# Vision-tower block on eight cores: second pair's first pixel group by chunks, variances' signals apart, new engine orders

**Profile.** The page is one execution under the profiler, slowest core; times in us unless marked ns, Lnnn a source line. Parts: engine busy times, 40 slices in busy tenths (PEclk is TensorE's granted clock), DMA queues, the critical chain, the costliest instruction groups (busy, mean ns, idle before and its releaser), DMA issues.

```text
span 116.9 us, 2141 instructions; the slowest of 8 cores (114.7 to 116.9 us)
## 1 busy us (share of the span) xinstructions
PE 108.7 (93%) x673; PEld 103.0 (88%) x673; DVE 98.4 (84%) x285; ACT 62.9 (54%) x153; POOL 32.6 (28%) x42
## 2 busy tenths in 40 slices
PE   6957999999999999999999999999999997999950
PEld 6617969999899999999999999998999997999950
DVE  0249859999999999978985999599999999995770
ACT  5123070386126004656566178999559999856500
POOL 6000200322952124450120030306063435435100
PEclk9998599999999999999999999999999999999999
DMA  3999999960000000100201000000000002103132
GB/s 101 224 279 303 306 320 302 318 226 2 3 0 0 0 6 1 45 11 1 48 11 51 4 0 0 6 0 0 0 0 0 0 8 72 69 14 123 69 119 87
DMA packets 5314, 9.13 MB, mean 78 GB/s; under 512 B 530, under 2 KB 3512, under 8 KB 5304
## 3 DMA queue, kind: packets, MB, share of 16 engines
q1 hardware_dynamic: 5304, 9.01, 24.8%
HBM read 7.40 MB, written 1.61 MB: 77 GB/s over the span
## 4 chain that ended last, share of the span: by engine, by line
PE 49%; DVE 31%; DMA 6%; issue 5%; POOL 4%; SPq 1%; ACT 1%; DVEq 0%; ACTq 0%
PE bank L827 12%; PE bank L828 11%; PE bank L829 11%; DMA first<-in_first 6%; PE bank L935 6%; PE bank L956 4%; DVE statY L665 3%; PE bank L851 3%; POOL rstd L557 2%; DVE xkL L282 2%; POOL rstd_shift L562 2%; DVE xk L748 2%; DVE ZL L282 1%; DVE pat2L L282 1%; DVE h2T L740 1%
## 5 line engine op out<-in xcount | busy, mean ns | idle before, releaser
L557 POOL TENSOR_TENSOR rstd<-var_epsX,minus_half 98x4 f32<-98x4 f32 x4 | 5.7, 1436 | 18.2 <-DVE var_epsX L687 18.2
L935 PE MATMUL bank<-hT,q 128*98 128x98 f32 (+1 forms) x64 | 9.8, 297 | 0.0
L956 PE MATMUL bank<-PT,ht 98*128 98x196 f32 (+1 forms) x64 | 9.7, 302 | 0.0
L956 PEld LDWEIGHTS bank<-PT,ht 98*128 98x128 f32 x64 | 9.4, 191 | 0.2 <-issue 0.2
L595 ACT ACTIVATE P<-P,neg_max 98x98 f32<-98x98 f32 (+1 forms) x16 | 6.5, 408 | 5.4 <-DVE neg_max L728 5.4
L562 POOL TENSOR_TENSOR rstd_shift<-var_epsY,minus_half 98x4 f32<-98x4 f32 x4 | 4.4, 1102 | 15.8 <-DVE var_epsY L687 15.8
L935 PEld LDWEIGHTS bank<-hT,q 128*98 128x98 f32 x64 | 8.2, 166 | 0.2
L827 PE MATMUL bank<-pat1H,WpH 128*128 128x392 f32 x16 | 6.1, 379 | 2.1 <-DVE pat1L L282 1.9
L458 ACT ACTIVATE x2t<-bank,rstd_shift 98x256 f32<-98x256 f32 x14 | 7.2, 590 | 0.1
L827 PE MATMUL bank<-xkH,w3H 128*128 128x392 f32 x16 | 5.7, 356 | 0.6 <-DVE xkL L282 0.6
L721 DVE CUSTOM_DVE_ANT_0 P<-bank,row_x,rstd 98x98 f32<-98x98 f32 (+1 forms) x16 | 5.4, 366 | 0.8 <-PE bank L937 0.8
(11 more groups left out here) (180 smaller groups left out, 371.3 us busy)
## 6 DMA issues: line engine op xcount, KB each, us to landing
pix<-in_x SPq DMA_DIRECT2D x6, 392.0 KB, 8.1
first<-in_first SPq DMA_DIRECT2D x6, 328.0 KB, 6.7
out<-gate SPq DMA_DIRECT2D x7, 196.0 KB, 1.9
first<-in_x SPq DMA_DIRECT2D x3, 392.0 KB, 6.6
row_x<-stored_line_x SPq DMA_DIRECT2D x3, 150.1 KB
qk<-in_attn_qk SPq DMA_DIRECT2D x1, 256.0 KB, 10.5
ov<-in_attn_ov SPq DMA_DIRECT2D x1, 256.0 KB, 10.6
first<-in_ffn_W_r SPq DMA_DIRECT2D x1, 256.0 KB, 6.6
```

Of the source, the lines that this page charges most:

```text
L557: pool.tensor_tensor(rstd[a][:], var_eps["X"][a][:], minus_half[:], ALU.pow).then_inc(rstd_x.sem(a), 1)
L935: pe.matmul(bank("S", a, i)[0:TT, query_block(h)], q[a % Q_RING][:, c, qs], hT[a][:, c, ks], start=c == 0, stop=False)
L956: mm = pe.matmul(bank("Z", a, m)[:, i * T + k * TT:(i + 1) * T], ht[a % HT_RING][:, 2 * i + k, e], PT[a % 2][:, i, key_block(k)], start=k ...
```

**Timings so far.**

- time, median of 3 runs: 118.78 us (118.57 to 119.15)
- profiled execution: time: 118.72 us
- profiled execution: span of the slowest core (core 5): 116.9 us
- spans of the other cores: 114.7 to 116.5 us
- mean granted TensorE clock, core 5 / the others: 0.984 / 0.993 to 1.000
- busy on core 5: PE, PEld: 108.7 us (93%), 103.0 us (88%)
- busy: DVE, ACT, POOL: 98.4 us (84%), 62.9 us (54%), 32.6 us (28%)
- chain that ended last, by engine: PE 49%, DVE 31%, DMA 6%, issue 5%, POOL 4%

**Task.**

```python
patches = x.reshape(n, c, 14, 16, 14, 16).transpose(0, 2, 4, 3, 5, 1).reshape(n, 196, 768)
h = einsum('npd,ed->npe', patches, W) + b + pos              # D = 256
u = layernorm(h)
s = einsum('bsd,de,bte->bst', u, qk, u) / 16, causal mask, softmax
h = h + einsum('bst,btd,de->bse', attn, u, ov)
y = layernorm(h); y_prev = y shifted by one token, zero first
xr = mu_r * y + (1 - mu_r) * y_prev
xk = mu_k * y + (1 - mu_k) * y_prev
out = h + sigmoid(xr @ W_r.T) * (square(relu(xk @ W_k.T)) @ W_v.T)
```

**Change tried.** The second pair's first pixel group (chunks 6 and 7 in the code) is loaded by two DMAs instead of one, split chunk by chunk (the high parts on ScalarE, the low parts on GpSimd and VectorE), and multiplied by a new function, embed_chunk, as each chunk is ready. The steps of the variances are signalled by two semaphores, gaps and squares, in place of one. The orders of all five engines, the PSUM banks and the share of work among the engines are made anew.

```diff
-    "pat_high": "vaavaaava", "pat_low": "vvvvgvvvv", "embed_T": "avaavvva", "ht_done": "vaavvvva", "q_done": "aavavvaa",
-    "p_normal": "vvavavvvavaaavvv", "pt_done": "vvaaaavvaaaaaaaa", "z_high": "avvaaaaa", "prev_r": "aaaavaaa",
+    "wp_low": "ggvvvv", "pat_high": "-aaaaavva", "pat_low": "-vvggvvgg", "last_gated": "vv", "embed_T": "vaaaaaaa",
+    "ht_done": "aaavaaaa", "q_done": "vvvvvaaa", "p_normal": "avaaavavvvaaavvv", "pt_done": "vvaaaaaaaaaaaavv",
...
-    "result_done": "ggvvgvvv", "ov_high": "v", "ov_low": "v", "added": "vv", "x_row_copied": "v", "x_line_copied": "ava",
+    "result_done": "ggvvvvv", "ov_high": "a", "ov_low": "g", "added": "gg", "x_row_copied": "a", "x_line_copied": "vaa",
...
         def first_high_part(eng, n):
             eng.wait_ge(first_came[n], 16)
+            if n >= PC:
+                for m in range(DC):
+                    eng.wait_ge(*embedded[m].done(0, 0))
-            copy(eng, pat[n // 2][0][:, n % 2, :], pix[n // 2][:, n % 2, :]).then_inc(first_high.sem(0, n), 1)
+            copy(eng, pat[n // 2 % PG][0][:, n % 2, :], pix[n // 2][:, n % 2, :]).then_inc(first_high.sem(0, n), 1)
...
+            def chunk_of_second(n):
+                sp.dma_start(pix[n // 2][:, n % 2, :], x[0, 0, :, n % 2, :]).then_inc(first_came[n], 16)
...
-            patches(1, 0); patches(1, 1); patches(1, 2); weight(0); weight(1); patches(2, 0); patches(2, 1); weight(2)
+            chunk_of_second(6); chunk_of_second(7); patches(1, 1); patches(1, 2); weight(0); weight(1); patches(2, 0)
...
-            wp_low_part(pool, 5); patches_low(pool, 2, 1); rstd_of_x(0); weight_low_part(pool, 0); weight_low_part(pool, 2)
+            wp_low_part(pool, 0); wp_low_part(pool, 1); first_low_part(pool, 6); chunk_sum(pool, 0); chunk_sum(pool, 1)
+            patches_low(pool, 2, 0); patches_low(pool, 2, 1); ov_low_part(pool); rstd_of_x(0); weight_low_part(pool, 3)
...
-            wp_high_part(act, 0); wp_high_part(act, 1); first_high_part(act, 2); wp_high_part(act, 3); first_high_part(act, 4)
-            embedding(act, 0, 0); patches_high(act, 1, 1); patches_high(act, 1, 2); patches_high(act, 2, 1)
+            wp_high_part(act, 3); first_high_part(act, 4); wp_high_part(act, 5); first_high_part(act, 6)
+            first_high_part(act, 7); embedding(act, 0, 1); patches_high(act, 1, 1); hidden_high(act, 0, 0)
...
-            def variance_square(a, v, parts):
+            def variance_square(a, v, gaps, squares):
                 mean_gap = mean_gaps[v][a]
-                dve.wait_ge(*parts.done(a, 0))
-                dve.scalar_tensor_tensor(mean_gap[:], mean_gap[:], 0.25, mean_gap[:], ALU.mult, ALU.mult).then_inc(parts.sem(a), 1)
+                dve.wait_ge(*gaps.done(a, 0))
+                dve.scalar_tensor_tensor(mean_gap[:], mean_gap[:], 0.25, mean_gap[:], ALU.mult, ALU.mult).then_inc(squares.sem(a), 1)
...
-            wp_low_part(dve, 4); first_low_part(dve, 4); wp_high_part(dve, 5); patches_high(dve, 1, 0); patches_low(dve, 1, 0)
-            hidden_high(dve, 0, 0); embedding(dve, 0, 1); hidden_low(dve, 0, 0); patches_low(dve, 1, 1)
+            columns_ready(); wp_high_part(dve, 0); wp_high_part(dve, 1); first_high_part(dve, 2); wp_high_part(dve, 2)
+            first_low_part(dve, 2); wp_low_part(dve, 2); first_high_part(dve, 3); first_low_part(dve, 3); wp_low_part(dve, 3)
+            wp_high_part(dve, 4); wp_low_part(dve, 4); first_low_part(dve, 4); wp_low_part(dve, 5); first_low_part(dve, 7)
+            embedding(dve, 0, 0); hidden_high(dve, 0, 1); patches_low(dve, 1, 1); hidden_low(dve, 0, 0); hidden_low(dve, 0, 1)
...
-            kk_low_part(dve, 3, 1); result(dve, 2, 1); gating(3, 0); result(dve, 3, 0); gating_last(0); result_last(0)
-            gating_last(1); result_last(1)
+            gating(2, 1); kk_low_part(dve, 3, 0); kk_low_part(dve, 3, 1); result(dve, 2, 1); gating(3, 0); result(dve, 3, 0)
+            gating_last(0); gating_last(1); result_last(0); result_last(1)
...
+            def embed_chunk(n, m, *free):
+                wait(pe, *free)
+                pe.wait_ge(*wp_low.done(0, n - PC))
+                pe.wait_ge(*first_low.done(0, n))
+                e = slice(m * 128, (m + 1) * 128)
+                mm = three_pass(bank("E", 1, m)[:, 0:PAIR], (WpH[:, n - PC, e], WpL[:, n - PC, e]),
+                                [part[:, n % 2, :] for part in pat[0]], n == PC, False)
+                if n == PC + 1:
+                    mm.then_inc(embedded[m].sem(1), 1)
...
-            embed(1, 0, 0); turn_h(0, 0); turn_h(0, 1); embed(1, 0, 1); embed(1, 1, 0); embed(1, 1, 1); embed(1, 2, 1)
+            embed_chunk(6, 0); embed_chunk(6, 1); turn_h(0, 0); turn_h(0, 1); embed_chunk(7, 0); embed_chunk(7, 1)
+            embed(1, 1, 0); embed(1, 1, 1); mean_columns(0); mean_columns(1); embed(1, 2, 1); embed(1, 2, 0); embed(2, 0, 1)
```

More of the change, by code:

```diff
@@ L202, in f32 @@
             return tile.bitcast(F32)
-        first_came = [sem(f"first_came{n}") for n in range(PC)]
+        first_came = [sem(f"first_came{n}") for n in range(PC + 2)]
         w_came = [sem(f"weight_came{n}") for n in range(5)]
@@ L218, in pix_came @@
             group = PG * a + g
-            return pix_in[ring(a, g)], 16 * len(range(PG, group + 1)[(group - PG) % RING::RING])
+            return pix_in[ring(a, g)], 16 * len(range(PG + 1, group + 1)[(group - PG - 1) % RING::RING])
         def came(sems, a, turned):
@@ L231, in block_kernel @@
         centred = [sem(f"centred{n}") for n in range(2)]
-        first_high, first_low = (Stage(sem, name, PC) for name in ("first_high", "first_low"))
+        first_high, first_low = (Stage(sem, name, PC + 3) for name in ("first_high", "first_low"))
         wp_high, wp_low = (Stage(sem, name, PC) for name in ("wp_high", "wp_low"))
@@ L250, in block_kernel @@
             4, "stats_x", "stats_y", "maxed", "exped", "p_normal", "pt_done")
-        parts_x, parts_y = Stage(sem, "parts_x", 3), Stage(sem, "parts_y", 5)
+        gaps_x, gaps_y = Stage(sem, "gaps_x", 2), Stage(sem, "gaps_y", 3)
+        squares_x, squares_y = Stage(sem, "squares_x", 1), Stage(sem, "squares_y", 2)
         x2_scaled, x2_done, prev_r, prev_k, mixed_r, mixed_k = stages(
@@ L508, in patches @@
                             sp.wait_ge(*embedded[m].done(0, f))
+                    elif (b, f) == (1, 0):
+                        wait(sp, *first_low.parts(0, PC, PC + 1))
                     else:
@@ L611, in _ @@
[L611 to L615, removed]
@@ new lines, in _ @@
+            patches_high(act, 1, 2); patches_high(act, 2, 0); patches_high(act, 2, 1); weight_high_part(act, 0)
+            patches_high(act, 2, 2); embedding(act, 1, 0); halve(act); ht_part(act, 0, 0); ht_part(act, 0, 1)
+            ov_high_part(act); weight_high_part(act, 2); weight_high_part(act, 3); embedding(act, 1, 1); embedding(act, 2, 0)
+            patches_high(act, 3, 2); embedding(act, 2, 1); row_of_x_copy(act, 0); ht_part(act, 1, 0); ht_part(act, 2, 0)
+            hidden_high(act, 1, 0); hidden_high(act, 1, 1); ht_part(act, 2, 1); embedding(act, 3, 0); embedding(act, 3, 1)
@@ new lines, in _ @@
+            line_of_x_copy(act, 2); exponential(0, 0); exponential(0, 1); exponential(0, 2); q_part(act, 2, 1)
+            hidden_high(act, 3, 0); exponential(0, 3); normal(act, 0, 0); hidden_high(act, 3, 1); normal(act, 0, 2)
+            normal(act, 0, 3); exponential(1, 0); exponential(1, 1); normal(act, 1, 0); exponential(1, 2); exponential(1, 3)
+            exponential(2, 0); normal(act, 1, 2); exponential(2, 1); pt_part(act, 0, 2); pt_part(act, 0, 3)
+            pt_part(act, 1, 0); pt_part(act, 1, 1); pt_part(act, 1, 2); ht_part(act, 3, 0); pt_part(act, 1, 3)
@@ new lines, in _ @@
+            q_part(act, 3, 0); ht_part(act, 3, 1); exponential(2, 2); z_high_part(act, 0, 1); exponential(2, 3)
+            line_of_x_copy(act, 3); normal(act, 2, 2); normal(act, 2, 3); z_high_part(act, 1, 1); q_part(act, 3, 1)
+            exponential(3, 0); exponential(3, 1); exponential(3, 2); exponential(3, 3); normal(act, 3, 0)
+            x2_tokens(act, 0, 2); x2_tokens(act, 0, 3); pt_part(act, 2, 0); pt_part(act, 2, 1); pt_part(act, 2, 2)
+            pt_part(act, 2, 3); pt_part(act, 3, 0); pt_part(act, 3, 1); previous_r(act, 0, 0); previous_k(act, 0, 0)
@@ new lines, in _ @@
+            previous_k(act, 0, 1); z_high_part(act, 2, 0); z_high_part(act, 2, 1); r_high_part(act, 0, 0)
+            k_high_part(act, 0, 0); previous_r(act, 0, 1); x2_tokens(act, 1, 0); x2_tokens(act, 1, 1); x2_tokens(act, 1, 2)
+            x2_tokens(act, 1, 3); k_high_part(act, 0, 1); r_high_part(act, 0, 1); z_high_part(act, 3, 0)
+            z_high_part(act, 3, 1); previous_k(act, 1, 0); previous_r(act, 1, 0); previous_r(act, 1, 1); previous_k(act, 1, 1)
+            relu(act, 0, 0); square(act, 0, 0); tanh(0, 0); kk_high_part(act, 0, 0); k_high_part(act, 1, 0)
@@ new lines, in _ @@
```

(88 more changed lines are left out.)

119 lines of the change are left out of this document (25 added, 94 removed), and 27 rows, old and new, of the table BANKS.

**Effect.** Change in run time: +1.2%.

The changed kernel takes 120.40 us (median) beside 118.81 us for the kernel before; the ratio is 1.0118 with a 95% interval of 1.0075 to 1.0161. It is slower, and outside the predicted range of 116.7 to 119.5 us. The medians in this document are over all executions and the ratios over the fast ones alone: of the changed kernel's four, one took 129.65 us with two cores at a granted clock of 0.826, and the others 119.91 to 120.45 us. A later run of the same kernel on another chip gave 1.0135 (1.0104 to 1.0167).

A forecast was written before the change was run, and what follows sets the result against it. The prediction took TensorE to bound the kernel. Its terms (0.2 to 0.4, 0.2 to 0.3 and 0.1 us) summed to about 0.7 us off, giving 118.1 us, with a range of 116.7 to 119.5 us.

The forecast's parts named there:

- TensorE bounds the kernel, and its matmuls stay as they are: From 10.7 to near 112.6 us TensorE shows almost no idle time; the change leaves number and shapes of matmuls alone.
- Work moved from VectorE to ScalarE and GpSimd gives about 0.3 us back in the middle: In the middle, the moved work gives perhaps 0.3 us back of TensorE's 0.48 us idle in 86 to 97 us.
- The chunked split saves about 0.4 us where TensorE's clock stays up: Second pair's first group, product wanted at 13.9 us on a core whose clock stays up: about 0.4 us saved.
- The turns to token rows come 0.2 us earlier: Turns to token rows: about 0.2 us earlier, as both embedding copies run side by side.
- the tail gives at most 0.1 us: At the end, the last addition keeps its amount of VectorE work and loses at most 0.1 us of waiting.
- The waits at the start stay, and the low clock behind them comes back on some core: TensorE's 1.91 us wait until 9.23 us stays, counted 0; the slow matmuls after it, 1.6 us, return on some core.
- The strongest way to the other side: Middle: GpSimd or ScalarE in TensorE's way, 0.3 us waits, one more low-clock stretch, 120 us; slower by over 0.5%: 0.23.

**Why the prediction was wrong.**

**The main cause.** The kernel got 1.2% slower (120.40 beside 118.81 us) because the new orders put GpSimd's low parts of pixels, 1.9 us each, at the same time as short operations of VectorE from SBUF to SBUF, on seven cores the scalings of a centred weight and of its mean. Those operations, 0.62 and 0.17 us alone, were held to 2.19 and 0.79 us on core 4. What stood behind them on VectorE was then later than TensorE needed it, and TensorE waited, 0.99 us for a low part of pixels and 0.62 us for the first pair's rstd (the factor of the layer norm). Two runs show it. With GpSimd's two low parts cut to 8 columns, the ratio to the kernel before was 0.9999. With the whole computation kept and only the scalings moved to ScalarE, it was 0.9969, where the changed kernel beside it had 1.0135.

**The part that the orders play.** The first of the two waits needed TensorE's new order too. The low part that TensorE waited for was done at 27.95 us on core 4 in both kernels; before, TensorE came to it at 28.37 us, and in its new order at 27.01 us. So the held operations used up the lead that the new order asked of VectorE: with the scalings on ScalarE that low part was done at 25.50 us, 1.42 us earlier than in the changed kernel beside it. For rstd the variance was done 2.75 us later than before (30.77 and 28.02 us). Of this 1.1 us is the holding of its last step beside another GpSimd instruction, and 1.6 us the other work that VectorE's new order puts between that low part and the variance. TensorE's new order was not run with the old orders of the other engines.

**TensorE bounds the kernel, and its matmuls stay as they are.** Right: its busy time was 108.7 us before and 108.9 us after. What I drew from it, that the new orders "can win only what the rows show as lost", is a bound on the gain, and says nothing of a loss; I treated the lack of idle time as if it were slack. It was the opposite. Before, the first rstd ended at 31.25 us on core 5 and TensorE used it at 31.31 us after only 0.1 us of idle time, and the chain of waits ran through it. In that order, any delay of VectorE ahead of it had to show.

**Work moved from VectorE to ScalarE and GpSimd gives about 0.3 us back in the middle.** This is the step that failed. Its narrow form came true: the 0.48 us of idle time at 86 to 97 us went to zero. But GpSimd is not a place beside VectorE. VectorE's busy time fell by 6.9 us, and yet within what was left 2.2 us at one spot (the scalings) and 1.1 us at another (the variance) were spent standing. The term of 0.3 us gained came with 1.6 us of waits that the sum had at nothing. The trace before already held the warning, and I hadn't read it as one. Here are VectorE's cast of a pixel group on core 5 of the kernel before at 20.48 us, with GpSimd idle, and at 30.83 us:

```profile
20.48 0.56 DVE L276 CAST pat0H<-first 128x784 fp32r<-128x784 f32 x1
...
30.83 3.34 DVE L276 CAST pat1H<-pix 128x784 fp32r<-128x784 f32 x1
```

and GpSimd's instructions at that time:

```profile
28.63 2.62 POOL L557 TENSOR_TENSOR rstd<-var_epsX,minus_half 98x4 f32<-98x4 f32 x1 [4.38 <-DVE var_epsX L687]
31.23 1.27 POOL L282 TENSOR_TENSOR w0L<-qk,w0H 128x512 fp32r<-128x512 f32 x1
32.46 1.28 POOL L282 TENSOR_TENSOR w2L<-first,w2H 128x512 fp32r<-128x512 f32 x1
```

The same cast took six times as long, and ended at 34.17 us, after GpSimd's last instruction had ended at 33.74 us. There it cost TensorE nothing, as nothing behind it was urgent. The change made the same thing happen where something was.

**The chunked split saves about 0.4 us where TensorE's clock stays up.** Right on the wait, wrong on the time. With that part alone in the kernel before, both chunks split on VectorE, the waits of 0.34 to 1.03 us for the second pair's first group, which three cores had, were gone, but other small waits of 0.25 to 0.51 us took their place on some cores, and the ratio was 1.0021 (0.9987 to 1.0056).

**The turns to token rows come 0.2 us earlier, and the tail gives at most 0.1 us.** The sign is right; the size of the first isn't shown. The products with the averaging matrix, at about 20 us, came 0.2 us earlier as the median of the cores, once the embedding matmuls that moved behind them (1.07 us) are counted in, but in a second trace of the same kernel it was 0.9 us. From the start of the last matmul to the end of the last addition it took 1.56 us before (core 5) and 1.31 us after (core 4), so the tail gave 0.25 us.

**The waits at the start stay, and the low clock behind them comes back on some core.** Right. On core 4 TensorE still waited 1.26 us until 9.55 us, now for a low part of the embedding weights. On core 3, behind waits of 1.58 and 0.56 us, the granted clock was 0.50 in 12 to 14 us, its lower level of 1.2 GHz. The slowest core of the trace, core 4, had none of it (1.000).

**The strongest way to the other side.** I gave it as GpSimd or ScalarE "in TensorE's way in the middle", with waits of 0.3 us and 120 us in all. That the total was near is luck: the low parts made by GpSimd were not what TensorE waited for, but what held up VectorE; the two waits were 0.99 and 0.62 us; and the further stretch of low clock that it counted did not come on core 4. I gave slower only 0.23, as I hadn't looked for operations of VectorE that take longer than their like.

**Where the 1.6 us sit.** From the averaging products to the last matmul 2.0 us were lost (93.4 us as the median of the cores, 91.4 us before, with the moved matmuls counted in): 1.6 us in the two waits, the other 0.4 us in gaps too short for the rows, which I haven't traced one by one. About 0.2 us at the start and 0.25 us in the tail came back. With the scalings on ScalarE the distance was 91.4 us, that of the kernel before, so the 0.4 us hang on the same cause.

**What to carry to other kernels.**

Before moving work from VectorE to GpSimd, look in the timeline for operations of VectorE that take longer than their like, and see whether GpSimd is busy at that time: the sum of busy times counts held time as work and doesn't show it. Put GpSimd's long operations beside VectorE's operations that read PSUM, or beside ones that nothing waits for, and give the urgent ones from SBUF to SBUF to ScalarE where it idles. An engine that is full without gaps has no slack: follow the chain of waits to the products that arrive just in time, and price a delay of each. Where the change moves a product of TensorE forward, ask again when its inputs are done.

**What the runs showed of the hardware.**

- Where GpSimd's tensor_tensor was already running, VectorE's tensor_scalar and cast from SBUF to SBUF, and its operations with two SBUF inputs, ended only after it. An operation of 0.15 us took 1.26 us beside 1.37 us of GpSimd. A reduction over SBUF (0.69 us) and operations with an input in PSUM (0.75 us for two, statistics 0.42 us) kept their durations beside GpSimd.
- The Trainium skill, page "SBUF — State Buffer", section "SBUF: two separate sides", states that the two engines share a port pair that is "an exclusive lock, not a bandwidth split", which the instruction that starts first holds to its end, and names VectorE's operations in a 2-port mode, or with two SBUF inputs against a GpSimd operation that reads SBUF. The durations above agree with that; the 7.65 us beside five instructions in a row, below, go beyond one instruction.
- The holding goes both ways. GpSimd's rstd, 98x4 elements, took 1.01 us as its median in the changed kernel and 2.77 us on core 4 beside VectorE's subtraction, cast and subtraction (0.96, 0.55 and 0.68 us), which kept their own durations.
- GpSimd instructions that follow each other without a gap may let VectorE in between or not. One subtraction, 0.68 us elsewhere, took 7.65 us beside five of them, and ended 0.55 us behind the last. But the mean's scaling, held by one low part until 23.16 us on core 4, ended at 23.19 us, when the next low part had started at 23.11 us. What decides it isn't shown.
- The chip mattered little for this comparison: the changed kernel gave 1.0118 and 1.0135 on two chips.
